# A shifted-window attention block: x transposed on 64x64 array tiles, the deviation spread from a step-zero stationary, the residual of tiles 1 to 5 split over ScalarE and GpSimd

## The chip, the cores and the metric

The kernel runs on one core of a Trainium2 chip. The metric is device time in microseconds (us) of one execution, as a median of runs. In the profile the engines are PE (TensorE, with PEld for its weight loads), DVE (VectorE), ACT (ScalarE), POOL (GpSimd) and SP (SyncE). All data are float32 apart from the row maxima, which are handed on in bfloat16.

## What is computed

Input x has 16 images of 64 channels and 16x16 pixels. One block of a shifted-window transformer is computed, with window 8, shift 4, 8 heads of 8 channels, and 256 hidden channels:

```
xn = layer_norm_over_channels(x) * g1 + b1
w  = windows of 8x8 of roll(xn, (-4, -4))
a  = softmax(q k^T / sqrt(8)) v           # per window and head, q, k, v = w in_w^T + in_b
y  = x + roll back(windows back((a out_w^T + out_b) proj_w^T + proj_b))
z  = layer_norm_over_channels(y) * g2 + b2
out = y + fc2(gelu(fc1(z)))
```

## The kernel before, in words

The work is cut into 8 tiles of two images each; a tile is 128 partitions (two groups of windows, `w`, with 64 channels or 64 pixels each) by 256 columns. The program is written engine by engine, with an instruction order made by hand and semaphores between the engines; no scheduler moves anything. After a start-up each engine runs rounds, `slot(t)` for t = 0 to 7 (on TensorE round 0 is `first_slot`). "Round t" below is that slot. In round t TensorE does the scores of tile t+1 and the transposed scores of tile t in one interleaved group (`scores_both`, L362), half w = 0, then `shift_scores` (L382, subtracts the row maxima), the projections of tile t+3 (`project_qk` L290, `project_v` L301), the weighing of the values of the second half of tile t-1 (`weigh_values` L401) and `project_out(t-2)` (L419); then `scores_both` for w = 1, `shift_scores`, `x_transpose(t+4)` (L277), `y_spread(t-3)` (L441), `weigh_values(t, 0)` and `y_sum(t-2)` (L432), which sums y and its square over channels. In the last two rounds `y_spread` stands in the first half, ahead of `shift_scores`. Behind the rounds come the products of the hidden layer, `fc1` and `fc2`, with the last spreads between them.

VectorE finds the row maxima (`find_max` L640, two per round, one for each half of the scores of tile t+1), scales and transposes the attention, adds the residual (`residual` L684), and makes the variance (`ln2_var` L692) and the scaled z (`ln2_scale` L709) of the second norm. ScalarE does the exponentials (`exponentiate` L915), copies q, k and v out of PSUM (`copy_qk` L884, `copy_v` L898), copies the transposed x (`copy_xn` L878), squares y (`square_y` L927) and the mean (`square_mean` L943). GpSimd spreads the maxima (`spread_max` L1043), takes deviations by a power (`ln1_rstd`, `ln2_rstd` L1052) and widens the deviation of y to 128 columns (`ln2_widen` L1059), which TensorE then transposes. For the tiles in `SPLIT` (L228), 3 and 4, the residual is done in two steps, `bias_y` (L921) on ScalarE out of PSUM into `y_part`, and an addition on GpSimd (`residual` L1067); those are worked on in rounds 5 and 6.

PSUM has `ps_s` and `ps_t` (scores, two banks each), `ps_m` (projections and transposed x, two banks), `ps_u` (weighed values) and `ps_o` (out projection and sums of y). The transposed scores of both halves of a tile use `ps_t`, apart from the second half of tiles 5, 6 and 7, which uses `ps_m` (L225). So in rounds up to 4 `scores_both(t+1, 0, t, 0)` waits for the exponential of the second half of tile t-1:

```
if k + w >= 1 and scores_t_bank(k, w) is ps_t:
    pe.wait_ge(probs_done, 2 * k + w - (k > TILES - 3))
```

ScalarE's round has this order, each waiting in turn:

```
exponentiate(t, 0); copy_qk(t + AHEAD); copy_v(t + AHEAD)
bias_y(t - 2)            # tiles in SPLIT
square_y(t - 2)
exponentiate(t, 1); copy_xn(t + AHEAD + 1); square_mean(t - 2)
```

Of the kernel before, what the change touches and what calls it, by code (L numbers as in the profile page):

```python
# [9 lines left out]
ALU = mybir.AluOpType  # L10
# [9 lines left out]
P = 128  # L20
# [28 lines left out]
def swin_block_kernel(nc, x_tok_d, x_ch_d, early_d, ident_d, late_d, out_d):  # L49
    ctx = ExitStack()  # L50
    with ctx:
# [69 lines left out]
        y_var = sb("y_var", [P, BLK, 32])  # L121
        rstd2 = sb("rstd2", [P, BLK, 2])
        rstd2_x = sb("rstd2_x", [P, 2, BLK, P])
        z_all = sb("z_all", [P, ALL])
# [72 lines left out]
        y_rstd_done = sem("y_rstd_done")  # L197
        y_rstd_wide = sem("y_rstd_wide")
        y_rstd_spread = sem("y_rstd_spread")
# [27 lines left out]

        SPLIT = (TILES - 5, TILES - 4)  # L228

# [3 lines left out]
        def spread_bank(k):  # L233
            if k < TILES - 4:
                return ps_m[:, 1, :]
            return (ps_u[:, 0, 0:], ps_u[:, 0, TOK:], ps_o[:, 0, 0:], ps_o[:, 0, TOK:])[k - TILES + 4]

# [34 lines left out]
        def _(pe):  # L272
# [4 lines left out]
            def x_transpose(k):  # L277
                if k == 0:
                    pe.wait_ge(x_first_scaled, 1)
                    pe.wait_ge(ident_loaded, 16)  # L280
                else:
                    pe.wait_ge(x_scaled, k)
                if k >= 1:
                    pe.wait_ge(v_copied, 2 * k)
                for n in range(BLK):
                    ins = nc.tensor.transpose(ps_m[:, 0, n * P:(n + 1) * P],  # L286
                                              xhat[:, k % 2, n * P:(n + 1) * P], ident)
                ins.then_inc(x_transposed, 1)

            def project_qk(k):  # L290
                pe.wait_ge(xn_copied, k + 1)
                if k >= 2 * AHEAD + 1:
                    pe.wait_ge(z_done, k - 2 * AHEAD)
                for w in range(2):
                    r = slice(C * w, C * w + C)
                    for s in range(2):
                        ins = nc.tensor.matmul(ps_m[C * s:C * s + C, w, 0:TOK], w_qkv[r, C * s:C * s + C],  # L297
                                               xn[r, k % 2, :], start=True, stop=True, tile_position=(C * w, C * s))
                ins.then_inc(qk_projected, 1)
# [38 lines left out]
            def scores_t_ready(k, w):  # L338
# [8 lines left out]
                if scores_t_bank(k, w) is ps_m:  # L347
                    pe.wait_ge(z_done, k - 3)
                    if k == TILES - 3:
                        pe.wait_ge(v_copied, 2 * TILES)  # L350
                    else:
                        pe.wait_ge(probs_done, 2 * k)
# [66 lines left out]
            def project_out(k):  # L419
# [4 lines left out]
                if k >= 1:  # L424
                    pe.wait_ge(y_var_row_done, k)
                for j in range(4):
                    u, c = j // 2, 32 * (j % 2)
# [13 lines left out]
            def y_spread(k):  # L441
                pe.wait_ge(y_rstd_wide, k + 1)
                if k < 2:
                    pe.wait_ge(v_copied, 2 * (k + 2 * AHEAD + 1))
                    if k == 1:
                        pe.wait_ge(z_done, 1)
                elif k < TILES - 4:
                    pe.wait_ge(probs_done, 2 * (k + 4))
                elif k == TILES - 4:
                    pe.wait_ge(sums_transposed, TILES)  # L450
                elif k == TILES - 2:
                    pe.wait_ge(y_var_done, TILES)
                for n in range(BLK):
                    ins = nc.tensor.transpose(spread_bank(k)[:, n * P:(n + 1) * P], rstd2_x[:, k % 2, n, :], ident)
                ins.then_inc(y_rstd_spread, 1)
# [74 lines left out]
            def slot(t):  # L530
# [5 lines left out]
                if t == 1:  # L536
                    x_transpose(AHEAD + 1)
                if t >= TILES - 2:
                    y_spread(t - AHEAD - 1)
                shift_scores(t, 0)  # L540
# [53 lines left out]
            fc1(1, 0)  # L594
            y_spread(TILES - 4)
            y_spread(TILES - 3)
# [16 lines left out]
        def _(dve):  # L613
# [95 lines left out]
            def ln2_scale(k):  # L709
                dve.wait_ge(y_rstd_spread, k + 2 if k in (TILES - 4, TILES - 2) else k + 1)  # L710
                nc.vector.tensor_tensor(z_all[:, tokens(k)].rearrange("q (j b i) -> q j b i", j=4, b=BLK),
                                        y_all[:, tokens(k)].rearrange("q (j b i) -> q j b i", j=4, b=BLK),
                                        spread_bank(k)[:, 0:TOK].rearrange("q (b j i) -> q j b i", j=4, b=BLK),
                                        op=ALU.mult).then_inc(z_done, 1)
# [62 lines left out]
            def slot(t):  # L777
                if AHEAD < t < TILES - 2:
# [5 lines left out]
                if t >= TILES - 2:  # L784
                    ln2_scale(t - AHEAD - 1)
                if t == 0:
# [76 lines left out]
            transpose_attn(TILES - 1)  # L863
            ln2_scale(TILES - 4)
            ln2_scale(TILES - 3)
# [11 lines left out]
        def _(act):  # L877
            def copy_xn(k):  # L878
                act.wait_ge(x_transposed, k + 1)
                if k >= 2:  # L880
                    act.wait_ge(v_projected, k - 1)
                nc.scalar.activation(xn[:, k % 2, :], ps_m[:, 0, 0:TOK], ACT.Copy).then_inc(xn_copied, 1)

# [135 lines left out]
        def _(pool):  # L1019
# [32 lines left out]
            def ln2_rstd(k):  # L1052
                pool.wait_ge(y_var_done, k + 1)
                if k >= 1:
                    pool.wait_ge(y_rstd_wide, k)
                nc.gpsimd.tensor_tensor(rstd2[:], y_var[:, :, 0:2],  # L1056
                                        minus_half[:].rearrange("q (n w) -> q n w", n=BLK), op=ALU.pow).then_inc(y_rstd_done, 1)

            def ln2_widen(k):  # L1059
                pool.wait_ge(y_rstd_done, k + 1)  # L1060
                if k >= 2:
                    pool.wait_ge(y_rstd_spread, k - 1)
                nc.gpsimd.tensor_scalar(rstd2_x[:, k % 2].rearrange("q w (u c) -> q w u c", u=2),  # L1063
                                        rstd2[:].unsqueeze(3).to_broadcast([P, BLK, 2, C]), 1.0, None,
                                        op0=ALU.mult).then_inc(y_rstd_wide, 1)

# [44 lines left out]
            for k in range(TILES - 3, TILES):  # L1111
                ln2_rstd(k)
                ln2_widen(k)

# [59 lines left out]
```

## Time and profile before

| | us |
|---|---|
| runs shown | 87.21 and 87.54, median 87.38 |
| the profiled execution | 87.30 |
| its span, first to last instruction | 85.5 |
| TensorE busy (92%) | 78.6 |
| VectorE busy (78%) | 66.8 |
| GpSimd busy (62%) | 53.2 |
| ScalarE busy (60%) | 51.0 |

The granted clock of TensorE was full speed (1.0) over the whole span. Durations below are of this one execution. Two views give a group of matmuls two figures: the timeline gives its first start and the length to its last end, which overlaps with the next group; the chain gives what it adds to the end of the group before it.

### The profile page before, as it was taken

The page shows a single profiled execution, that of the slowest core. Times are in us where ns is not written, and L with a number is a line of the kernel's source. Part 1 is how long each engine was busy: PE and PEld are TensorE (multiplying, and loading weights), DVE is VectorE, ACT ScalarE, POOL GpSimd, SP SyncE. Part 2 cuts the span into 40 slices and gives each one's busy share as a digit, 9 for nine tenths or more (in the row PEclk, how much of TensorE's full clock was granted, in tenths as well). Part 3 has the DMA queues.
Part 4 walks back from the last instruction along what each step waited for, and adds up shares of the span by engine and source line. Part 5 has one row for each costly group of instructions (what it writes and reads, how often), then busy time and mean ns, then how long its engine had stood idle before and what let it go on. Part 6 is the DMA issues. An engine that isn't in the chain of part 4 may idle for free.

```text
span 85.5 us, 3871 instructions
## 1 busy us (share of the span) xinstructions
PE 78.6 (92%) x1578; PEld 45.1 (53%) x1578; DVE 66.8 (78%) x216; ACT 51.0 (60%) x85; POOL 53.2 (62%) x64
## 2 busy tenths in 40 slices
PE   5997999986999999899999999999999999999950
PEld 5984748444756664664666555464464423333420
DVE  4999998989999979979989999999753954333250
ACT  0395898975468746768578366543697655625400
POOL 7988819994693980999696596996807054800000
PEclk9999999999999999999999999999999999999999
DMA  0999610111111111111111111000000000032142
GB/s 21 204 332 393 287 38 8 50 46 54 46 37 32 61 38 65 38 53 32 54 45 51 42 46 54 31 8 0 8 0 0 0 8 0 0 123 83 39 162 87
DMA packets 3617, 5.72 MB, mean 67 GB/s; under 512 B 1072, under 2 KB 1840, under 8 KB 3472
## 3 DMA queue, kind: packets, MB, share of 16 engines
q1 hardware_dynamic: 2736, 3.08, 11.1%
q10 hardware_dynamic: 864, 2.40, 7.9%
q8 instruction: 12, 0.20, 0.9%
q14 instruction: 5, 0.04, 0.2%
HBM read 2.66 MB, written 1.05 MB: 43 GB/s over the span
## 4 chain that ended last, share of the span: by engine, by line
PE 62%; DVE 24%; issue 8%; ACT 1%; DVEq 0%; ACTq 0%
PE ps_s L323 13%; PE ps_u L414 8%; PE ps_u L484 5%; DVE row_max L644 4%; PE ps_t L323 3%; DVE stats L624 3%; PE ps_t L468 3%; PE ps_m L297 3%; PE ps_t L397 3%; PE ps_s L468 2%; PE ps_o L428 2%; PE ps_m L286 2%; PE ps_o L484 2%; DVE sums L663 2%; DVE masked L820 2%
## 5 line engine op out<-in xcount | busy, mean ns | idle before, releaser
L1047 POOL TENSOR_TENSOR max_x<-max_t,early 128x512 bf16<-128x512 bf16 x14 | 14.7, 1047 | 9.3 <-DVE max_t L657 9.3
L644 DVE TENSOR_REDUCE row_max<-ps_s 128x16 f32<-128x1024 f32 x15 | 18.1, 1205 | 0.9 <-PE ps_s L323 0.6
L919 ACT ACTIVATE probs<-ps_t 128x1024 f32<-128x1024 f32 x13 | 13.3, 1024 | 8.8 <-PE ps_t L397 8.4
L323 PE MATMUL ps_s<-masked,qk 32*64 32x256 f32 x240 | 16.4, 386 | 1.6 <-DVE row_max L644 0.7
L323 PE MATMUL ps_t<-masked,qk 32*64 32x256 f32 x224 | 15.3, 387 | 0.0
L1056 POOL TENSOR_TENSOR rstd<-y_var,minus_half 128x4 f32<-128x4 f32 x8 | 8.3, 1032 | 6.9 <-DVE y_var L707 6.9
L323 PEld LDWEIGHTS ps_s<-masked,qk 32*64 32x64 f32 x240 | 8.1, 131 | 6.0 <-issue 2.5
L414 PE MATMUL ps_u<-probs,vz 128*32 128x64 f32 x512 | 10.5, 222 | 0.0
L414 PEld LDWEIGHTS ps_u<-probs,vz 128*32 128x32 f32 x512 | 7.9, 109 | 3.4 <-issue 3.0
L1032 POOL TENSOR_TENSOR rstd<-var,minus_half 128x4 f32<-128x4 f32 x8 | 8.5, 1062 | 1.0 <-DVE var L632 0.4
L663 DVE STREAM_TRANSPOSE sums<-ps_u 128x512 f32<-128x512 f32 x8 | 5.6, 703 | 2.8 <-PE ps_u L414 2.8
L323 PEld LDWEIGHTS ps_t<-masked,qk 32*64 32x64 f32 x224 | 7.3, 131 | 0.8 <-issue 0.4
L1063 POOL TENSOR_SCALAR rstd_x<-rstd 128x256 f32<-128x256 f32 x8 | 6.8, 856 | 0.7
L275 PE MATMUL ps_t<-zeros 128*128 128x128 f32 x32 | 6.3, 353 | 1.0 <-DVE zeros L818 1.0
L929 ACT ACTIVATE y_both<-y_both 128x256 f32<-128x256 f32 x8 | 3.3, 417 | 6.2 <-DVE y_both L689 3.9
L888 ACT ACTIVATE qk<-ps_m,b_qk 128x512 f32<-128x512 f32 x7 | 4.8, 685 | 2.9 <-PE ps_m L309 2.9
L1089 POOL MEMSET masked<- 128x2048 f32 x3 | 5.3, 1804 | 1.8 <-DVE row_max L644 1.8
L275 PEld LDWEIGHTS ps_t<-zeros 128*128 128x128 f32 x32 | 5.6, 258 | 1.1 <-DVE zeros L818 1.0
L910 ACT ACTIVATE vz<-ps_m 64x256 f32<-64x256 f32 x16 | 5.9, 371 | 0.2
L297 PE MATMUL ps_m<-xn,w_qkv 64*64 64x256 f32 x64 | 5.1, 391 | 0.2
L428 PE MATMUL ps_o<-attn,w_out 128*32 128x256 f32 x64 | 4.9, 380 | 0.2 <-DVE y_var_row L702 0.2
L484 PE MATMUL ps_u<-hidden,late 128*64 128x512 f32 (+1 forms) x24 | 4.9, 530 | 0.0
(114 smaller groups left out, 148.5 us busy)
## 6 DMA issues: line engine op xcount, KB each, us to landing
masked<-qk SPq DMA_DIRECT2D x54, 32.0 KB, 2.2
x_ch<-x_ch_d ACTq DMA_DIRECT2D x1, 1024.0 KB, 8.6
out_d<-result SPq DMA_DIRECT2D x3, 256.0 KB, 2.5
x_tok<-x_tok_d ACTq DMA_DIRECT2D x1, 512.0 KB, 6.7
late<-late_d ACTq DMA_DIRECT2D x1, 352.0 KB, 5.9
x_tok<-x_tok_d SPq DMA_DIRECT2D x2, 128.0 KB, 3.4
x_tok<-x_tok_d ACTq DMA_DIRECT2D x1, 256.0 KB, 5.5
out_d<-result SPq DMA_DIRECT2D x2, 128.0 KB, 2.3
```

What stands on the lines that cost most here:

```text
L275: nc.tensor.matmul(ps[:, 0, 0:P], zeros[:], zeros[:], start=True, stop=True)
L297: ins = nc.tensor.matmul(ps_m[C * s:C * s + C, w, 0:TOK], w_qkv[r, C * s:C * s + C], xn[r, k % 2, :], start=True, stop=True, tile_position ...
L323: return nc.tensor.matmul(ps[o:o + L, g, n * TOK:(n + 1) * TOK], qk[r:r + RG, b, w, t], masked[r:r + RG, b, :, w, t], start=(n == 0), stop ...
L414: ins = nc.tensor.matmul(u5[32 * h:32 * h + 32, w, n, :, g, :], vz[:, k % VB, w, n, SLOTS * g + h, :], probs[:, w, c:c + L], start=True, s ...
L484: ins = nc.tensor.matmul(fc2_bank(s, a)[C * w:C * w + C, 0, a:b], w_fc2_t[:, m * C:(m + 1) * C], hidden[:, s % 2, m, w, a:b], start=(m == ...
L644: nc.vector.tensor_reduce(row_max[:, w, 0:16], score_bank(k, w)[:].rearrange("q g (h j) -> q (g h) j", j=L), axis=AX.X, op=ALU.max).then_i ...
L663: nc.vector.transpose(sums[:].rearrange("q n r -> q (n r)"), ps_u[:, 0, :]).then_inc(sums_transposed, 1)
L919: nc.scalar.activation(probs[:, w, :], scores_t_bank(k, w)[:].rearrange("q g c -> q (g c)"), ACT.Exp).then_inc(probs_done, 1)
L1032: nc.gpsimd.tensor_tensor(rstd1[:, b, :], var1[:, b, :], minus_half[:], op=ALU.pow).then_inc(x_rstd_done, 1)
L1047: nc.gpsimd.tensor_tensor(max_x[:, k % 2, w, :].rearrange("q (n i) -> q n i", n=16), bf16_high(max_t[:, w, :]).unsqueeze(1).to_broadcast([ ...
L1056: nc.gpsimd.tensor_tensor(rstd2[:], y_var[:, :, 0:2], minus_half[:].rearrange("q (n w) -> q n w", n=BLK), op=ALU.pow).then_inc(y_rstd_done, 1)
L1063: nc.gpsimd.tensor_scalar(rstd2_x[:, k % 2].rearrange("q w (u c) -> q w u c", u=2), rstd2[:].unsqueeze(3).to_broadcast([P, BLK, 2, C]), 1. ...
```

## The change

It has three parts. First, `x_transpose` takes eight plain products of 64x64 against the identity, on the four 64x64 tiles of the array, in place of two transposes of 128x128; the result lies in both banks of `ps_m`, and `copy_xn` reorders it. Second, GpSimd's widening goes; `y_spread` multiplies a stationary read with step zero (one column of the deviation repeated 32 or 64 times) by the identity, and writes in the order of y into the second half of `ps_o` (or of `ps_u`); `ln2_scale` reads it straight. The spread stands in every round from 3 on, behind `weigh_values(t, 0)`, and the waits on `ps_m` become waits on `ps_o`. Third, `SPLIT` holds tiles 1 to 5, not 3 and 4.

```diff
-        SPLIT = (TILES - 5, TILES - 4)
+        SPLIT = (1, 2, 3, 4, 5)
...
         def spread_bank(k):
-            if k < TILES - 4:
-                return ps_m[:, 1, :]
-            return (ps_u[:, 0, 0:], ps_u[:, 0, TOK:], ps_o[:, 0, 0:], ps_o[:, 0, TOK:])[k - TILES + 4]
+            if k < TILES - 3:
+                return ps_o[:, 0, TOK:2 * TOK]
+            return (ps_u[:, 0, TOK:2 * TOK], ps_o[:, 0, 0:TOK], ps_o[:, 0, TOK:2 * TOK])[k - TILES + 3]
...
                 for n in range(BLK):
-                    ins = nc.tensor.transpose(ps_m[:, 0, n * P:(n + 1) * P],
-                                              xhat[:, k % 2, n * P:(n + 1) * P], ident)
+                    for u in range(2):
+                        r = slice(L * u, L * u + L)
+                        for w in range(2):
+                            c = n * P + C * w
+                            ins = nc.tensor.matmul(ps_m[C * w:C * w + C, u, n * L:(n + 1) * L],
+                                                   xhat[r, k % 2, c:c + C], ident[r, L * u:L * u + L],
+                                                   start=True, stop=True, tile_position=(L * u, C * w))
...
             def project_qk(k):
                 pe.wait_ge(xn_copied, k + 1)
-                if k >= 2 * AHEAD + 1:
-                    pe.wait_ge(z_done, k - 2 * AHEAD)
...
                 if scores_t_bank(k, w) is ps_m:
-                    pe.wait_ge(z_done, k - 3)
...
             def project_out(k):
...
+                if 2 <= k < TILES - 1:
+                    pe.wait_ge(z_done, k - 1)
...
             def y_spread(k):
-                pe.wait_ge(y_rstd_wide, k + 1)
...
+                pe.wait_ge(y_rstd_done, k + 1)
+                if k < TILES - 3:
+                    pe.wait_ge(y_done, k + 2)
+                elif k == TILES - 3:
                     pe.wait_ge(sums_transposed, TILES)
-                elif k == TILES - 2:
+                else:
                     pe.wait_ge(y_var_done, TILES)
-                for n in range(BLK):
-                    ins = nc.tensor.transpose(spread_bank(k)[:, n * P:(n + 1) * P], rstd2_x[:, k % 2, n, :], ident)
+                cols = 32 if k < TILES - 2 else C
+                for b in range(BLK):
+                    for c in range(0, P, cols):
+                        out = spread_bank(k)[c:c + cols].rearrange("q (j b i) -> q j b i", j=4, b=BLK)
+                        ins = nc.tensor.matmul(out[:, :, b, :],
+                                               rstd2[:, k % 2, b, c // C:c // C + 1].to_broadcast([P, cols]), ident,
+                                               start=True, stop=True, tile_position=(0, c))
...
-                if t >= TILES - 2:
-                    y_spread(t - AHEAD - 1)
...
-                if AHEAD <= t < TILES - 3:
+                weigh_values(t, 0)
+                if t >= AHEAD:
                     y_spread(t - AHEAD)
-                weigh_values(t, 0)
...
             fc1(1, 0)
-            y_spread(TILES - 4)
             y_spread(TILES - 3)
...
             def ln2_scale(k):
-                dve.wait_ge(y_rstd_spread, k + 2 if k in (TILES - 4, TILES - 2) else k + 1)
...
+                dve.wait_ge(y_rstd_spread, k + 2 if k == TILES - 2 else k + 1)
+                if k < TILES - 3:
+                    dve.wait_ge(y_msq_done, k + 2)
...
             for t in range(TILES):
                 slot(t)
+            ln2_scale(TILES - 4)
             ln2_var(TILES - 3)
...
-            def ln2_widen(k):
...
-                    ln2_widen(t - AHEAD)
```

In VectorE's rounds 6 and 7 `ln2_scale` moves from behind the first `find_max` to the opening of the round. The order of the instructions changes at three places as follows.

TensorE, the end of round 3, before: the scores of tile 4 and tile 3 (second half), the shift, x of tile 7, the spread of tile 0, the values, the sums of y, and the opening of round 4.

```order
L323 MATMUL ps_s<-masked,qk 64x256 x4
L323 MATMUL ps_t<-masked,qk 64x256 x4
L397 MATMUL ps_t<-max_x,minus_sel 64x512 x4
L286 MATMUL ps_m<-ident_sb,xhat 128x128 x2
L454 MATMUL ps_m<-ident_sb,rstd_x 128x128 x2
L414 MATMUL ps_u<-probs,vz 32x2x32 x16
L437 MATMUL ps_o<-y_both,early 32x128 x4
L323 MATMUL ps_s<-masked,qk 64x256 x4
```

The same place in the changed kernel:

```order
L324 MATMUL ps_s<-masked,qk 64x256 x4
L324 MATMUL ps_t<-masked,qk 64x256 x4
L397 MATMUL ps_t<-max_x,minus_sel 64x512 x4
L288 MATMUL ps_m<-ident_sb,xhat 64x64 x8
L414 MATMUL ps_u<-probs,vz 32x2x32 x16
L455 MATMUL ps_o<-ident_sb,rstd 32x4x32 x8
L439 MATMUL ps_o<-y_both,early 32x128 x4
L324 MATMUL ps_s<-masked,qk 64x256 x4
```

Two transposes have become eight products, and the spread stands behind the values and ahead of the sums.

ScalarE, from the end of round 2 to the opening of round 4: `probs` is written by the exponentials, `qk` and `vz` by the copies, `y_part` by the bias, `y_both` by the square, `xn` by the copy of x.

```order
 L947 ACTIVATE y_msq<-ps_o 128x64
 L919 ACTIVATE probs<-ps_t 128x1024
 L888 ACTIVATE qk<-ps_m,b_qk 128x512
 L910 ACTIVATE vz<-ps_m 64x32x8 x2
+L925 ACTIVATE y_part<-ps_o,b_out 128x256
 L929 ACTIVATE y_both<-y_both 128x256
 L919 ACTIVATE probs<-ps_t 128x1024
-L882 ACTIVATE xn<-ps_m 128x256
+L880 ACTIVATE xn<-ps_m 128x2x2x64
 L947 ACTIVATE y_msq<-ps_o 128x64
```

The bias comes in between the copy of v and the square, ahead of the second exponential.

GpSimd, rounds 3 and 4: `max_x` is the spread of the maxima, `rstd` the deviation of y, `rstd_x` its widening, `y_both` the residual.

```order
 L1047 TENSOR_TENSOR max_x<-max_t,early 128x512
 L1056 TENSOR_TENSOR rstd<-y_var,minus_half 128x4
-L1063 TENSOR_SCALAR rstd_x<-rstd 128x256
+L1061 TENSOR_TENSOR y_both<-y_part,x_ch 128x256
 L1047 TENSOR_TENSOR max_x<-max_t,early 128x512 x2
 L1056 TENSOR_TENSOR rstd<-y_var,minus_half 128x4
-L1063 TENSOR_SCALAR rstd_x<-rstd 128x256
+L1061 TENSOR_TENSOR y_both<-y_part,x_ch 128x256
```

The addition stands where the widening stood, ahead of the next spread of a maximum.

## Rows read from the trace of the kernel before

**Rows 1.** The page, part 4: shares of the chain that ended last, by engine.

```profile
PE 62%; DVE 24%; issue 8%; ACT 1%; DVEq 0%; ACTq 0%
```

**Rows 2.** Timeline of PE: start us, us, engine, line, operation, count, [idle before].

```profile
35.65 0.45 PE L323 MATMUL ps_s<-masked,qk 32*64 32x256 f32 x4 [0.31 <-ACT probs L919]
...
41.73 0.45 PE L323 MATMUL ps_s<-masked,qk 32*64 32x256 f32 x4
...
47.47 0.45 PE L323 MATMUL ps_s<-masked,qk 32*64 32x256 f32 x4
...
49.34 0.61 PE L428 MATMUL ps_o<-attn,w_out 128*32 128x256 f32 x8
50.05 0.45 PE L323 MATMUL ps_s<-masked,qk 32*64 32x256 f32 x4
```

**Rows 3.** The chain in order of time, rounds 2 and 3: start us, us, what.

```profile
33.61 0.41 DVE y_both L689
...
34.48 1.03 ACT probs L919
35.51 0.14 issue
...
37.54 0.23 PE ps_m L309 x16
...
38.35 0.43 PE ps_o L428 x8
...
40.18 0.37 PE ps_m L286 x2
...
40.56 0.44 PE ps_m L454 x2
...
41.58 0.22 PE ps_o L437 x8
```

**Rows 4.** Timeline of ACT, rounds 3 and 5.

```profile
37.16 1.02 ACT L919 ACTIVATE probs<-ps_t 128x1024 f32<-128x1024 f32 x1 [1.27 <-PE ps_t L397]
38.08 0.68 ACT L888 ACTIVATE qk<-ps_m,b_qk 128x512 f32<-128x512 f32 x1
38.65 0.77 ACT L910 ACTIVATE vz<-ps_m 64x256 f32<-64x256 f32 x2
...
40.23 1.02 ACT L919 ACTIVATE probs<-ps_t 128x1024 f32<-128x1024 f32 x1 [0.19 <-PE ps_t L397]
...
50.02 0.47 ACT L925 ACTIVATE y_part<-ps_o,b_out 128x256 f32<-128x256 f32 x1
51.67 0.42 ACT L929 ACTIVATE y_both<-y_both 128x256 f32<-128x256 f32 x1 [1.17 <-POOL y_both L1069]
51.99 1.00 ACT L919 ACTIVATE probs<-ps_m 128x1024 f32<-128x1024 f32 x1
```

**Rows 5.** Timeline of POOL, rounds 3 and 5.

```profile
39.65 0.86 POOL L1063 TENSOR_SCALAR rstd_x<-rstd 128x256 f32<-128x256 f32 x1
40.47 1.05 POOL L1047 TENSOR_TENSOR max_x<-max_t,early 128x512 bf16<-128x512 bf16 x1
...
50.91 0.72 POOL L1069 TENSOR_TENSOR y_both<-y_part,x_ch 128x256 f32<-128x256 f32 x1
```

**Rows 6.** The chain in order of time, from round 5 to the end.

```profile
52.23 0.43 PE ps_o L437 x8
...
57.60 0.43 PE ps_o L437 x8
...
67.65 0.71 DVE z_all L711 x2
...
74.29 0.71 PE ps_o L454 x4
```

**Rows 7.** Timeline of DVE, rounds 3 and 4: the scaling of the attention.

```profile
41.02 0.78 DVE L673 TENSOR_TENSOR attn_tok<-sums,recip 128x256 f32<-128x256 f32 x1
...
47.10 0.41 DVE L673 TENSOR_TENSOR attn_tok<-sums,recip 128x256 f32<-128x256 f32 x1
```

More of the change, by code:

```diff
@@ L121, in swin_block_kernel @@
         y_var = sb("y_var", [P, BLK, 32])
-        rstd2 = sb("rstd2", [P, BLK, 2])
-        rstd2_x = sb("rstd2_x", [P, 2, BLK, P])
+        rstd2 = sb("rstd2", [P, 2, BLK, 2])
         z_all = sb("z_all", [P, ALL])
@@ L197, in swin_block_kernel @@
         y_rstd_done = sem("y_rstd_done")
-        y_rstd_wide = sem("y_rstd_wide")
         y_rstd_spread = sem("y_rstd_spread")
@@ L441, in y_spread @@
             def y_spread(k):
-                pe.wait_ge(y_rstd_wide, k + 1)
[L443 to L449, printed above, removed]
+                pe.wait_ge(y_rstd_done, k + 1)
+                if k < TILES - 3:
+                    pe.wait_ge(y_done, k + 2)
+                elif k == TILES - 3:
                     pe.wait_ge(sums_transposed, TILES)
-                elif k == TILES - 2:
+                else:
                     pe.wait_ge(y_var_done, TILES)
-                for n in range(BLK):
-                    ins = nc.tensor.transpose(spread_bank(k)[:, n * P:(n + 1) * P], rstd2_x[:, k % 2, n, :], ident)
+                cols = 32 if k < TILES - 2 else C
[5 more added lines that the diff above has]
+                                               start=True, stop=True, tile_position=(0, c))
                 ins.then_inc(y_rstd_spread, 1)
@@ L709, in ln2_scale @@
             def ln2_scale(k):
-                dve.wait_ge(y_rstd_spread, k + 2 if k in (TILES - 4, TILES - 2) else k + 1)
-                nc.vector.tensor_tensor(z_all[:, tokens(k)].rearrange("q (j b i) -> q j b i", j=4, b=BLK),
-                                        y_all[:, tokens(k)].rearrange("q (j b i) -> q j b i", j=4, b=BLK),
-                                        spread_bank(k)[:, 0:TOK].rearrange("q (b j i) -> q j b i", j=4, b=BLK),
+                dve.wait_ge(y_rstd_spread, k + 2 if k == TILES - 2 else k + 1)
+                if k < TILES - 3:
+                    dve.wait_ge(y_msq_done, k + 2)
+                nc.vector.tensor_tensor(z_all[:, tokens(k)], y_all[:, tokens(k)], spread_bank(k),
                                         op=ALU.mult).then_inc(z_done, 1)
@@ L777, in slot @@
             def slot(t):
-                if AHEAD < t < TILES - 2:
+                if t > AHEAD:
                     ln2_scale(t - AHEAD - 1)
@@ L783, in slot @@
                     find_max(t + 1, 0)
-                if t >= TILES - 2:
-                    ln2_scale(t - AHEAD - 1)
                 if t == 0:
@@ L863, in _ @@
             transpose_attn(TILES - 1)
-            ln2_scale(TILES - 4)
             ln2_scale(TILES - 3)
@@ L881, in copy_xn @@
                     act.wait_ge(v_projected, k - 1)
-                nc.scalar.activation(xn[:, k % 2, :], ps_m[:, 0, 0:TOK], ACT.Copy).then_inc(xn_copied, 1)
+                nc.scalar.activation(xn[:, k % 2, :].rearrange("q (n u i) -> q u n i", n=BLK, u=2),
+                                     ps_m[:, :, 0:P].rearrange("q u (n i) -> q u n i", n=BLK),
+                                     ACT.Copy).then_inc(xn_copied, 1)
             def copy_qk(k):
@@ L1053, in ln2_rstd @@
                 pool.wait_ge(y_var_done, k + 1)
[L1054 to L1057, printed above, removed]
-            def ln2_widen(k):
-                pool.wait_ge(y_rstd_done, k + 1)
                 if k >= 2:
                     pool.wait_ge(y_rstd_spread, k - 1)
-                nc.gpsimd.tensor_scalar(rstd2_x[:, k % 2].rearrange("q w (u c) -> q w u c", u=2),
-                                        rstd2[:].unsqueeze(3).to_broadcast([P, BLK, 2, C]), 1.0, None,
-                                        op0=ALU.mult).then_inc(y_rstd_wide, 1)
+                nc.gpsimd.tensor_tensor(rstd2[:, k % 2], y_var[:, :, 0:2],
+                                        minus_half[:].rearrange("q (n w) -> q n w", n=BLK), op=ALU.pow).then_inc(y_rstd_done, 1)
             def residual(k):
@@ L1112, in _ @@
                 ln2_rstd(k)
-                ln2_widen(k)
 def kernel(**inputs):
```

## The prediction

> **What bounds the kernel now.** I read the page's share of the chain first: TensorE makes 62% of the chain that ends last, VectorE 24% [rows 1]. So what the change adds to or takes from TensorE counts nearly at full size where TensorE runs without a gap, and nothing where it waits. The second view was TensorE's timeline, for the length of a round (one `slot(t)`). The score pair that opens round 3 starts at 35.65, that of round 4 at 41.73, that of round 5 at 47.47 [rows 2]: round 3 takes 6.08 us, round 4 takes 5.74. The bracket at 35.65 is to be seen: TensorE had been idle 0.31 us until ScalarE's exponential was done.
>
> The chain in order of time says why. In round 2 it runs from VectorE's residual (33.61) to the exponential of the second half (34.48, 1.03 long) and 0.14 later to the scores [rows 3]. Between them ScalarE squares that residual, and as it works in order, `exponentiate(2, 1)` stood behind the square, which stood behind the residual. The next scores need it, because both halves of a tile use the one pair of banks `ps_t`. Whatever makes the residual late in rounds 2 to 4 therefore moves the next round. From round 5 on the second half goes to `ps_m`, and this tie is looser.
>
> ScalarE's own timeline gives its load [rows 4]. In round 3 it does the exponential at 37.16, q and k at 38.08, v at 38.65 for 0.77 (to 39.42), and at 40.23 the second exponential; the square lies between. There are only small holes in that stretch. In round 5 there are no copies, and there the split residual already runs: bias at 50.02 for 0.47, GpSimd's addition at 50.91 for 0.72 [rows 5], the square at 51.67 after a wait of 1.17, the exponential at 51.99 [rows 4].
>
> **The change part by part.** All is set against the profiled execution, 87.30 us (span 85.5 and 1.8 around it), 0.08 under the median 87.38.
>
> *x transposed in 64x64 tiles.* Two transposes of 128x128 go (0.37 on the chain, x2 records) and eight 64x64 products come. `project_v` is this very form, eight 64x64 products on the same four array tiles, x16 records, and takes 0.23 on the chain behind a group of the same shape [rows 3]. So 0.14 less where the neighbour has that shape; bounds: nothing and 0.14. Of the eight tiles, 0 and 1 stand in the start-up, where the first copy waits for the end of the group, which hardly moves; 2 and 3 lie beside VectorE's work; 6 and 7 fall into rounds 2 and 3, which end on ScalarE. Tiles 4 and 5 remain, one with neighbours of another shape: I take -0.2 for both together.
>
> One rule speaks against that tile shape. The Trainium skill (TensorEngine Tiling (Array Packing), section Restrictions and Gotchas) says that column tiling excludes the transpose mode for FP32, and its page TensorE: Matmul & The Clock Gate (section Terms) calls that mode four times faster; by them an estimate would be four times the array work on four tiles, thus 0.37 again, no gain, and a sum of 88.4. The trace shows the doubled records (x16 for eight against x2 for two) but 0.23 for the group, so here it does not bear the rule out.
>
> *The spread of the deviation.* Two transposes (0.44 in round 3 [rows 3]) become eight products of 128x32 with 128 columns, for tiles 0 to 5; four of 128x64 for tiles 6 and 7. A step-zero stationary is nowhere in the trace. From below: `y_sum`, four products of 128x32 with 128 columns, 0.22. From above: four transposes in one piece, 0.71 [rows 6]. Nearest is `project_out`, four products of 128x32 with 256 columns, as many columns in all: 0.43 [rows 3]. I take 0.43 each, no loss against 0.44. GpSimd's widening (0.86 [rows 5]) goes with it; GpSimd is not on the chain, so that is worth nothing by itself, but it frees GpSimd at 39.65, before the new residual is ready to start.
>
> *Where the spreads stand.* In rounds 3 and 4 the spread stays in place, behind the weighing of values and ahead of `y_sum`, and is hidden by the wait below. Rounds 5, 6 and 7 each get one in their second half: 3 x 0.43 = 1.29. Against that, rounds 6 and 7 lose the one in their first half (-0.44 in round 7; in round 6 VectorE's maximum is next late, so I count a third, -0.15). `y_sum` took 0.43 in rounds 5 and 6 against 0.22 in round 3 [rows 3, 6], because it waited for the square; the spread now covers that, -0.42. In round 5 the pair at 50.05 stood 0.10 behind the end of `project_out` (49.34 and 0.61 [rows 2]) for VectorE's maximum, which a later round meets in time: -0.10. Sum +0.18. The waits on the second half of `ps_o` are new: `y_spread(t-3)` stands behind `residual(t-2)`, with `y_sum`, which needs it anyway, and the next scores queued behind it; `project_out` behind `ln2_scale`, which VectorE does at the opening of the round, ahead of its first maximum; `ln2_scale` behind the squared mean, which `ln2_var` waited for already.
>
> *The residual of tiles 1, 2 and 5 moved to ScalarE and GpSimd.* VectorE loses 3 x 0.41. In rounds 3 and 4 ScalarE and GpSimd get a row of work that starts when the copy of v has ended and all of which the second exponential must wait for. From the opening of the scores: first exponential +1.51 (37.16 - 35.65); +0.92 to the q/k copy; +0.57 to v; +0.77 for v, which makes 3.77; bias 0.47, 4.24; GpSimd's addition 0.72, 4.96; square to exponential 0.32 (51.67 to 51.99), 5.28; two hand-overs of 0.04 (51.63 to 51.67), 5.36; the exponential 1.02 and its 0.14 to the scores, 6.52. ScalarE's instructions overlap by up to 0.1, so I take 6.45. TensorE's own work is shorter, so this becomes the length of the round: +0.37 in round 3 (6.08), +0.71 in round 4 (5.74), together +1.08. What is queued behind the waiting square is the exponential, the copy of x and the squared mean. Bounds: nothing, if it hides, and 1.22 with the 6.52. In round 7 the second exponential is wanted only behind two groups of `fc1`, and in rounds 5 and 6 the split ran before as well, so I count nothing there.
>
> *The end.* The spreads of tiles 4 and 5, a piece of four transposes, shrink to one, and VectorE scales one tile there instead of two (0.71 on the chain [rows 6]): -0.35, once. The last two spreads go from 0.71 to 2 x 0.43: +0.15. Together -0.2.
>
> Sum: -0.2 + 0.18 + 1.08 - 0.2 = +0.86, thus 88.16, said as 88.2.
>
> **The rivals.**
> *The ScalarE row hides.* For it: TensorE has a gapless round of 6 us. Against it: the bracket of 0.31 in rows 2, from the same tie with a shorter row. Then rounds 3 and 4 keep TensorE's pace, -0.15 and 0 for 1.08: 87.3 - 0.2 + 0.18 - 0.15 - 0.2 = 86.9, not slower than before.
> *VectorE was the bound.* With 24% of the chain, three residuals of 0.41 would come off in full: 87.3 - 1.23 - 0.4 = 85.7. Against it: in rounds 3 and 4 the next `find_max` waits for TensorE's scores anyway.
> *The spreads are dear.* If a step-zero stationary or eight small groups cost the 0.71 of the upper bound, four spreads outside rounds 3 and 4 and the two last cost 0.28 more each: 88.2 + 1.7 = 89.9. It decides from 0.6 each on.
> *GpSimd stops VectorE.* `attn_tok` took 0.78 at 41.02 while GpSimd worked on max_x (40.47 to 41.52), and 0.41 without such company [rows 5, 7]. Three more rounds with GpSimd's addition at 0.37 each, if VectorE were the one waited for: 88.2 + 1.1 = 89.3. Against it: VectorE has room where the exponential is late. The Trainium skill (SBUF — State Buffer, section SBUF: two separate sides) states it as a lock of a shared port that an operation with two SBUF inputs and a GpSimd operation hold in turn; by that rule, the trace agrees.
>
> **How the numbers follow.** Forecast 0.57; row hides 0.17; VectorE the bound 0.08; spreads dear 0.10; GpSimd in the way 0.08. The bounds of the spread alone (0.22 to 0.71, six of them) move the forecast by 1.3 down (six times 0.21) and 1.7 up, 86.9 to 89.9; leaving out the outer ends gives 86.6 to 89.4, the lower end taking in half of the way to 85.7. About 2% (1.75 us) is what a measurement of this kernel can tell from no change, so below 85.6 is faster: 0.05, from VectorE as the bound; above 89.1 is slower: 0.14, from the two cases at 89.9 and 89.3; within: 0.81.
>
> **What would show it.** Right: rounds 3 and 4 both near 6.45 from score pair to score pair, TensorE idle about 0.5 there until `exponentiate`, ScalarE's square waiting for GpSimd's sum; spread groups of about 0.43; x groups of about 0.23 to 0.33; one `ln2_scale` ahead of the next to last variance. Wrong: rounds 3 and 4 at 6 us or below with no wait on the exponential; spread groups over 0.6; VectorE's `attn_tok` over 0.7 in several rounds and TensorE waiting for its maximum. A time under 86.6 would mean that the tie through `ps_t` does not hold as I read it.

## The result and the profile after

The changed kernel took 89.94 us (median of 11 runs, 88.92 to 90.54) against 87.85 us for the kernel before (median of 10, 87.21 to 89.15): a ratio of 1.0204, 95% interval 1.0142 to 1.0265. The forecast was 88.2 us with a range of 86.6 to 89.4, so the time lies above the range. A kernel's runs fall into a fast and a slow state, and ratios compare fast with fast; two profiles, e1's (89.02 us against 87.59 to 88.84) and e4's (100.01 against 92.37 to 93.10), are of slow runs, so no cause rests on these two alone. The profiled execution of the changed kernel took 89.97 us with a span of 88.2; that of the kernel before took 87.30 with a span of 85.5. These two lie further apart (2.65 us of span) than the ratio says (2.0% of 87.85 is 1.8 us): what follows takes the pair of profiles apart, not the medians.

The page of the changed kernel (busy time, share of the span, instructions; then the two instruction queues; then the shares of the chain) answers to [rows 1]:

```profile
PE 80.6 (91%) x1786; PEld 48.3 (55%) x1786; DVE 66.9 (76%) x213; ACT 52.2 (59%) x88; POOL 48.8 (55%) x59
...
q8 instruction: 14, 0.23, 1.2%
...
PE 64%; DVE 16%; issue 11%; POOL 3%; ACT 2%; ACTq 0%; POOLq 0%
```

VectorE's share of the chain fell from 24% to 16%, yet nothing was won: the share of "issue", time in which an engine waits for nothing that the profile shows, grew, and so did that of GpSimd. TensorE's instructions went from x1578 to x1786.

Where the 2.65 us are is read from the round openings in TensorE's timeline, as in [rows 2]. The changed kernel's rounds 3, 4 and 5 open here:

```profile
35.65 0.45 PE L324 MATMUL ps_s<-masked,qk 32*64 32x256 f32 x4 [0.32 <-ACT probs L919]
...
42.24 0.45 PE L324 MATMUL ps_s<-masked,qk 32*64 32x256 f32 x4 [0.15 <-ACT probs L919]
...
49.26 0.45 PE L324 MATMUL ps_s<-masked,qk 32*64 32x256 f32 x4 [0.49 <-ACT probs L919]
```

Each round's length is the difference of two such starts; "end" is from the first `fc1` to the end of the span. The last column is the run e2 below, which is the changed kernel with the old transposes of x.

| stretch | before | after | difference | forecast | e2 |
|---|---|---|---|---|---|
| up to round 3 | 35.65 | 35.65 | 0.00 | x: -0.2 (tiles 4, 5) | 35.63 |
| round 3 | 6.08 | 6.59 | +0.51 | +0.37 | 6.59 |
| round 4 | 5.74 | 7.02 | +1.28 | +0.71 | 6.60 |
| round 5 | 5.11 | 5.45 | +0.34 | rounds 5 to 7: | 5.06 |
| round 6 | 5.38 | 5.89 | +0.51 | together | 5.28 |
| round 7 | 4.91 | 4.98 | +0.07 | +0.18 | 4.98 |
| end | 22.64 | 22.58 | -0.06 | -0.2 | 22.58 |

The row of work on ScalarE that was forecast is there. Its timeline in round 3, which answers to [rows 4]:

```profile
37.16 1.03 ACT L919 ACTIVATE probs<-ps_t 128x1024 f32<-128x1024 f32 x1 [1.27 <-PE ps_t L397]
38.09 0.68 ACT L888 ACTIVATE qk<-ps_m,b_qk 128x512 f32<-128x512 f32 x1
38.66 0.77 ACT L910 ACTIVATE vz<-ps_m 64x256 f32<-64x256 f32 x2
39.45 0.47 ACT L925 ACTIVATE y_part<-ps_o,b_out 128x256 f32<-128x256 f32 x1
40.77 0.42 ACT L929 ACTIVATE y_both<-y_both 128x256 f32<-128x256 f32 x1 [0.84 <-POOL y_both L1061]
41.09 1.01 ACT L919 ACTIVATE probs<-ps_t 128x1024 f32<-128x1024 f32 x1
```

And GpSimd's addition, in its own timeline:

```profile
40.00 0.73 POOL L1061 TENSOR_TENSOR y_both<-y_part,x_ch 128x256 f32<-128x256 f32 x1 [0.43 <-ACT y_part L925]
```

Bias, GpSimd's addition (the bracket of 0.84), square, exponential, and then the scores at 42.24: from the first exponential to the next opening it is 5.08 us, and from 44.18 to 49.26 in round 4 again 5.08. The forecast had 4.94.

But round 4 is not 6.59 long. Its first scores, instead of 1.05 us, take 1.48, and the timeline shows a group that is stretched without any bracket:

```profile
42.24 0.45 PE L324 MATMUL ps_s<-masked,qk 32*64 32x256 f32 x4 [0.15 <-ACT probs L919]
42.27 0.45 PE L324 MATMUL ps_t<-masked,qk 32*64 32x256 f32 x4
42.48 0.42 PE L324 MATMUL ps_s<-masked,qk 32*64 32x256 f32 x4
42.53 0.40 PE L324 MATMUL ps_t<-masked,qk 32*64 32x256 f32 x4
42.69 0.85 PE L324 MATMUL ps_s<-masked,qk 32*64 32x256 f32 x5
43.12 0.45 PE L324 MATMUL ps_t<-masked,qk 32*64 32x256 f32 x4
...
51.69 0.83 PE L324 MATMUL ps_s<-masked,qk 32*64 32x256 f32 x5
...
56.38 0.40 PE L397 MATMUL ps_t<-max_x,minus_sel 64*64 64x512 bf16 x1 [0.21 <-issue]
...
59.58 0.62 PE L455 MATMUL ps_o<-ident_sb,rstd 128*32 128x128 f32 x16
60.25 0.43 PE L439 MATMUL ps_o<-y_both,early 128*32 128x128 f32 x8
```

"x5 0.85" where its neighbours have "x4 0.45" is a stop of some 0.4 us in the middle of products for which no releaser is shown. There are such stops in round 3's second scores (hidden under the wait for the exponential), in the first scores of round 4, in the second scores of round 5 (51.69), and twice in round 6: at 56.38, and ahead of `y_sum` at 60.25, which starts 0.67 behind the spread where it does so at 0.44 or 0.45 in rounds 3 to 5. Counted over TensorE's records (loads, products and semaphore instructions in order of their start), they stand at records 1730, 1986, 2498, 2754 and 3010: the 194th of a stretch of 256 each time. The instruction queue q8 brings 16 KB packets, 14 for 3657 records here, 12 for 3241 before, so one for about 256 records. In the kernel before no group in these rounds has a stop of this size.

That gave the theory to test: two separate costs, ScalarE's row (from the split) and stops of TensorE's instruction stream (from the x products, 224 records more), each with a rival.

### The profile page after: what moved, and what is told of

Its sections match the earlier page's. It is cut to its first block, busy times and chain, and to the rows that moved or that the text cites. A ratio compares the mean times of both kernels' runs of the same rounds, so it can differ in the third digit from the quotient of the medians.

```text
span 88.2 us, 4283 instructions
## 1 busy us (share of the span) xinstructions
PE 80.6 (91%) x1786; PEld 48.3 (55%) x1786; DVE 66.9 (76%) x213; ACT 52.2 (59%) x88; POOL 48.8 (55%) x59
## 3 DMA queue, kind: packets, MB, share of 16 engines
HBM read 2.66 MB, written 1.05 MB: 42 GB/s over the span
## 4 chain that ended last, share of the span: by engine, by line
PE 64%; DVE 16%; issue 11%; POOL 3%; ACT 2%; ACTq 0%; POOLq 0%
PE ps_s L324 13%; PE ps_u L414 7%; PE ps_u L487 5%; PE ps_s L471 4%; PE ps_t L324 3%; DVE stats L624 3%; PE ps_t L471 3%; PE ps_o L430 3%; DVE row_max L644 3%; PE ps_o L455 3%; PE ps_t L397 3%; PE ps_m L298 3%; PE ps_m L471 2%; ACT probs L919 2%; PE ps_o L487 2%
## 5 line engine op out<-in xcount | busy, mean ns | idle before, releaser
L324 PE MATMUL ps_s<-masked,qk 32*64 32x256 f32 x240 | 17.6, 387 | 2.0 <-ACT probs L919 1.0
L324 PEld LDWEIGHTS ps_s<-masked,qk 32*64 32x64 f32 x240 | 8.7, 131 | 7.2 <-issue 3.9
L1061 POOL TENSOR_TENSOR y_both<-y_part,x_ch 128x256 f32<-128x256 f32 x5 | 3.6, 729 | 5.6 <-ACT y_part L925 5.6
L397 PE MATMUL ps_t<-max_x,minus_sel 64*64 64x512 bf16 x44 | 4.9, 398 | 0.2 <-issue 0.2
```

What stands on the lines that cost most here:

```text
L324: return nc.tensor.matmul(ps[o:o + L, g, n * TOK:(n + 1) * TOK], qk[r:r + RG, b, w, t], masked[r:r + RG, b, :, w, t], start=(n == 0), stop ...
L397: ins = nc.tensor.matmul(t, minus_sel[r:r + L, 4 + g, :], max_x[r:r + L, k % 2, w, :], start=False, stop=True, skip_group_check=True, tile ...
```

## The experiments

All ratios are to the kernel before, with 95% intervals; spans and rounds are of the profiled execution of each.

**e1: the split back to tiles 3 and 4.**

```diff
-        SPLIT = (1, 2, 3, 4, 5)
+        SPLIT = (3, 4)
```

> The changed kernel with the split put back to tiles 3 and 4; all else as changed. It asks what the split alone costs. Theory A (the row copy of v, bias, GpSimd's addition, square, exponential sets the length of rounds 3 and 4): round 3 falls from 6.59 to about 6.1, round 4 from 7.02 to about 6.2, the square follows VectorE's residual without a wait on GpSimd, and the time falls by 1.0 to 1.4 us against the changed kernel, ratio to the kernel before about 1.006 to 1.010. Theory B (TensorE's stops inside groups of products, 0.4 us each in rounds 3 to 6, are the whole cost): rounds 3 and 4 keep their length within 0.3 and the ratio stays above 1.015.

Ratio 1.0025 (0.9958 to 1.0091), span 87.2. Round 3 is 5.93 us (35.80 to 41.73) instead of 6.59. Beside the other two parts the split accounts for about 1.8% of the time. Three of the stops are still there, one of them 1.1 us long in round 6, again at the 194th record of 256:

```profile
54.31 0.41 PE L397 MATMUL ps_t<-max_x,minus_sel 64*64 64x512 bf16 x3
55.41 0.40 PE L397 MATMUL ps_t<-max_x,minus_sel 64*64 64x512 bf16 x1 [0.70 <-issue]
```

**e8: the split alone, on the kernel before.**

```diff
-        SPLIT = (TILES - 5, TILES - 4)
+        SPLIT = (1, 2, 3, 4, 5)
```

> The kernel before, with the residual split in tiles 1 to 5 and nothing else changed (the widening stays on GpSimd, ahead of the addition). Theory of ScalarE's row: round 3 is 6.58 (as in the run with x as before) plus 0.4 to 0.5, since the addition on GpSimd waits for the widening's end at 40.47 instead of starting at 40.00; round 4 is 6.58; before they were 6.08 and 5.74: +1.0 and +0.8, 87.3 us of span, ratio 1.018 to 1.024, no stops of TensorE inside a group. Rival (the split costs only together with the changed products): 1.000 to 1.008.

Ratio 1.0226 (1.0169 to 1.0284), span 87.8. Rounds 3 and 4 are 7.06 and 6.59 us, against 7.0 to 7.1 and 6.58 expected, without any stop. The row can be read in ScalarE's timeline; the widening makes its wait 1.32 where it was 0.84:

```profile
39.46 0.47 ACT L925 ACTIVATE y_part<-ps_o,b_out 128x256 f32<-128x256 f32 x1
41.25 0.42 ACT L929 ACTIVATE y_both<-y_both 128x256 f32<-128x256 f32 x1 [1.32 <-POOL y_both L1069]
41.57 1.00 ACT L919 ACTIVATE probs<-ps_t 128x1024 f32<-128x1024 f32 x1
```

So the split costs by itself what the row says in these two rounds, and the rival (only together with the changed products) falls. The ratio holds more than the row of the changed kernel: 0.47 of round 3 is the widening, which the change takes away, and round 7 grew by 0.65 (5.56 for 4.91), which no run takes apart.

**e2: the changed kernel with the transposes of x as before** (and the plain copy of them).

```diff
...
-                                                   xhat[r, k % 2, c:c + C], ident[r, L * u:L * u + L],
-                                                   start=True, stop=True, tile_position=(L * u, C * w))
+                    ins = nc.tensor.transpose(ps_m[:, 0, n * P:(n + 1) * P],
+                                              xhat[:, k % 2, n * P:(n + 1) * P], ident)
```

> The changed kernel with the transposes of x as before (two of 128x128 for each tile, and the plain copy behind them); spread and split as changed. TensorE's program has 224 records fewer (48 products, 96 passes with as many weight loads, and the rest from the two-record transposes). Theory A (the ScalarE row is the whole cost): no change within 0.3 us, ratio 1.017 to 1.023. Theory B (the longer program makes its code arrive late: stops of 0.3 to 0.6 us in TensorE every 256 records): most of the stops in rounds 3 to 6 go, the time falls by 0.6 to 1.2 us, ratio 1.007 to 1.013. In both, the groups of x take about 0.36 in place of 0.28 to 0.40.

Ratio 1.0102 (1.0065 to 1.0138), span 86.7. No stop over 0.2 us is left in rounds 3 to 6; rounds 3 and 4 are 6.59 and 6.60:

```profile
35.63 0.45 PE L319 MATMUL ps_s<-masked,qk 32*64 32x256 f32 x4 [0.31 <-ACT probs L912]
42.22 0.45 PE L319 MATMUL ps_s<-masked,qk 32*64 32x256 f32 x4 [0.46 <-ACT probs L912]
48.82 0.45 PE L319 MATMUL ps_s<-masked,qk 32*64 32x256 f32 x4 [0.48 <-ACT probs L912]
```

Both openings now show the wait for the exponential in full. The x products cost 1.4 us of span here, 1.0% in the medians, though the group itself is no longer than the transposes were.

**e5: the spread alone** (e2's and e1's edits together).

> The changed kernel with the old 128x128 transposes of x and the residual split in tiles 3 and 4 only: of the three parts the spread alone is left. Theory (the split's row costs about 1.8% and the stops of TensorE's instruction stream, which the x products bring about, about 1%): ratio to before 0.99 to 1.00, rounds 3 and 4 at 6.0 to 6.1 and 5.6 to 5.8 us, no stop inside a group in rounds 3 to 6. By my sum: +0.18 for three spreads, -0.2 at the end: 1.000. Rival (the spreads cost more than was read, so that their products and not the split make the loss): 1.005 to 1.015.

Ratio 1.0009 (0.9953 to 1.0066), span 86.5: no difference clear of noise. Rounds 3 and 4 are 6.07 and 5.92 us; the second lies above the 5.6 to 5.8 expected. The expectation of no stop missed too: one of 0.35 us stands at record 2242, the 194th again. Against e2 the split costs 0.9% here.

**e3: the spread by four products of 128x64** in tiles 0 to 5 too, 96 records fewer.

```diff
-                cols = 32 if k < TILES - 2 else C
+                cols = C
```

> The changed kernel with the spread of tiles 0 to 5 in four products of 128x64 in place of eight of 128x32: the same array time (two column groups in place of four, half as many products), 96 records fewer. Theory of dear spreads by work: the groups keep 0.44 and nothing changes within 0.2 us. Theory of late code: the stops in rounds 4 to 6 get shorter, -0.2 to -0.7 us. If 64-wide columns are worse in themselves, the groups rise over 0.5 each and the time by 0.2 to 0.4.

Ratio 1.0254 (1.0181 to 1.0327), span 88.0. The spread took longer: from its start to that of `y_sum` 0.58 to 0.59 us, against 0.44 in the changed kernel: over 0.5, as expected if 64-wide columns are worse in themselves. The other expectation came true beside it: of the stops that of record 1730 is left (0.66 us), and those in rounds 4 to 6 are gone. Rounds 4 to 6 became shorter by 0.83 together, rounds 3 and 7 longer by 0.61.

```profile
53.78 0.66 PE L455 MATMUL ps_o<-ident_sb,rstd 128*64 128x128 f32 x8
54.37 0.43 PE L439 MATMUL ps_o<-y_both,early 128*32 128x128 f32 x8
```

**e4: the instruction stream moved by extra waits**, already met, in TensorE's start-up.

```diff
+            for _ in range(72):
+                pe.wait_ge(zeros_set, 1)
-            warm_up(8)
+            warm_up(4)
...
```

(Further on 20, 16 and 32 such waits more.)

> The changed kernel with waits that are already met added in TensorE's start-up, where it idles, and four warm-up products fewer there: net 54 records more ahead of round 1, no work added behind. Theory of late code, delivered in blocks of 256 records: the stops inside groups stand 54 records earlier in the program than in the changed kernel (about 0.5 us earlier in each round, so in another group), 256 records apart as before; the time moves by at most 0.6 either way, as a stop falls on a place where TensorE waits anyway or not. Rival (the stops come from the work there: the masks' transfers, or the groups of scores themselves): they stay in the same groups and the time does not move by over 0.2.

Ratio 1.0581 (1.0498 to 1.0664), span 98.2. The time was expected to move by 0.6 us at most, and that missed. The run answers nothing on the stops: in the profiled execution TensorE starts at 4.91 us, and up to 28.7 its score products follow each other at 0.43 us a step where the changed kernel has 0.22, while the clock row reads 1.00 in both. Why they did, and how much of the 5.8% it makes, stays open. In e6 and e7 the start-up is left busy.

**e6 and e7: the stream moved by 48 and by 96 records**, by narrow warm-up products instead of wide ones.

```diff
+            def warm_up_narrow(products):
+                for _ in range(products):
+                    nc.tensor.matmul(ps_t[0:32, 0, 0:C], zeros[:, 0:32], zeros[:, 0:C], start=True, stop=True)
...
-            warm_up(8)
+            warm_up_narrow(16)
+            warm_up(4)
```

(e7: `warm_up_narrow(32)` and no `warm_up(8)`.)

> The changed kernel, of whose first eight warm-up products four are replaced by 16 narrow ones (zeros by zeros, nothing that the kernel uses): 48 records more of TensorE ahead of all its work, in about the same time. Theory of the instruction stream (blocks of 256 instructions that arrive late): the stops stay at record 194 of every 256 and so move to work 48 records earlier: the second round's values product at 37.95, the y_sum group at 41.69, the values product at 50.90, the scores at 54.81 (times of the changed kernel's trace), and the first scores of rounds 4 and 5 lose theirs of about 0.4 us. Rival (the stop belongs to the scores themselves, through the masked keys' reads or SBUF traffic): the first scores of rounds 4 and 5 keep it. Time, by either: 0.985 to 1.01 of the changed kernel.

> As e6, with all eight warm-up products replaced by 32 narrow ones: 96 records more ahead of the work. Theory of the instruction stream: stops at record 194 of 256 again, now in project_qkv's products at 37.49, the values product at 41.15, the second scores of round 5 at 50.00, the spread at 54.17. Rival: the first scores of rounds 4 and 5 keep them. Time: 0.985 to 1.01 of the changed kernel.

e6: ratio 1.0275 (1.0219 to 1.0331), span 88.0. The first scores of round 4 and the scores of round 5 (in the changed kernel the second ones, not the first) have no stop, and record 1986, now in the `y_sum` of round 3, has one, as expected:

```profile
42.65 0.85 PE L443 MATMUL ps_o<-y_both,early 128*32 128x128 f32 x8
43.56 0.45 PE L328 MATMUL ps_s<-masked,qk 32*64 32x256 f32 x4
...
43.80 0.42 PE L328 MATMUL ps_s<-masked,qk 32*64 32x256 f32 x4
```

The other three expected places have none. Rounds 3, 4 and 5 are 6.59, 6.58 and 5.06 us, as in e2. From the opening of round 3 to the first `fc1` it is 28.47 us against 29.93 in the changed kernel and 28.51 in e2; round 3 opens 1.32 later, since the narrow warm-up costs the start-up that much, so the total gains nothing: by the two ratios 1.007 of the changed kernel, within the 0.985 to 1.01 expected. e7: ratio 1.0377 (1.0317 to 1.0437), span 89.7, 1.017 of the changed kernel and above what was expected; start-up 2.55 us later. Its stops are at records 1730, 1986 and 2242, in the v projection, the weighing of values and `project_out`; the first two were expected there, the third was not, and two that were expected did not come. The timeline shows the stops of 1986 and 2242:

```profile
43.27 1.03 PE L418 MATMUL ps_u<-probs,vz 128*32 128x64 f32 x32
...
48.37 0.40 PE L434 MATMUL ps_o<-attn,w_out 128*32 128x256 f32 x1 [0.31 <-issue]
```

The stops keep their record and change the product in which they stand. That they belong to the scores or to their data is refuted. The packed traces, which hold the packets of q8 one by one, show what the stops have in common: in all runs, from 20 us on, each stop over 0.2 us at a 194th record ended 1.27 to 1.55 us after the newest packet had landed. In the two kernels with 3241 records (before and e8), no 194th record there came sooner than 1.63 us after a landing, and none has a stop. Some records that came as early elsewhere passed without one. The count, the moves and the landings together show a stop as TensorE waiting for its next block of code.

The Trainium skill (Runtime: NRT & Kernel Launch, section Instruction fetch mechanics) says that an engine's instructions come in blocks of 16 KiB, 256 instructions, on a DMA queue of its own. The trace agrees: 14 packets with 0.23 MB on q8, and stops a multiple of 256 records apart. The section also calls the crossing of a block mostly hidden; here the measurement decides, 0.2 to 0.7 us a stop (1.1 once, in e1), and none in the kernel before.

**e9 to e11: the square behind the second exponential** in the rounds of split tiles, to take GpSimd's wait out of the row; e9 with x as before, e10 with the x products, e11 as e9 with the 128x64 spread.

```diff
-                if tile_ok(t - 2):
+                if tile_ok(t - 2) and t - 2 not in SPLIT:
                     square_y(t - 2)
                 exponentiate(t, 1)
+                if t - 2 in SPLIT:
+                    square_y(t - 2)
```

> As e2 (the changed kernel with the old transposes of x), and in the rounds of tiles whose residual is split ScalarE takes the exponentials of the second half ahead of the square of y. Nothing else is moved. Theory of ScalarE's row: the wait of 0.84 for GpSimd's addition and the square's 0.33 leave the path to the next scores, which TensorE's own work then sets: round 3 falls from 6.59 to 6.05 to 6.2 us, round 4 from 6.60 to 5.7 to 5.9, the span from 86.7 to 85.3 to 85.7, ratio to the kernel before 0.990 to 1.002. Rival (the rounds are long for another reason, such as GpSimd's chain to the next tile's max_x, which the trace of e2 shows at 40.67 instead of 40.47): rounds 3 and 4 stay within 0.2 of 6.6, ratio 1.005 to 1.012.

> The changed kernel with its own x products, and ScalarE's order as in e9. Theory (row and instruction stream are two separate costs): rounds 3 and 4 lose the row's 0.4 to 0.8 each, but the denser rounds leave the code less time, so that stops at record 194 of 256 stay, at 0.4 to 1.1 us each: ratio 1.003 to 1.016, span 86.3 to 87.4, over that of e9 by 1.0 to 1.6. Rival (the stops came from the row's shift of the work and vanish with it): within 0.3 us of e9.

> As e9, with the spread by 4 products of 128x64 instead of 16 of 128x32 (tiles 0 to 5): 96 records fewer in the program (in the rounds 24 a tile, from 3433 towards the 3241 of the kernel before). Theory: no stop inside a group, the spread group as long as before (0.43 to 0.5 us, since e3 gained nothing by it), so within 0.4 us of e9 where e9 shows no stop, and faster by its stops where it shows some. Ratio to the kernel before 0.988 to 1.000. Rival (many small products are what the spread costs): the group falls to 0.25 us or less and the span by 0.6 us or more.

e9 went against my theory: ratio 1.0261 (1.0174 to 1.0347), span 88.4. Rounds 3 and 4 fell only from 6.59 and 6.60 to 6.41 and 6.40, and rounds 5 to 7 grew from 5.06, 5.28 and 4.98 to 5.85, 5.79 and 5.69. ScalarE's and TensorE's timelines in round 4 say why:

```profile
46.62 1.02 ACT L912 ACTIVATE probs<-ps_t 128x1024 f32<-128x1024 f32 x1 [0.31 <-PE ps_t L392]
47.53 0.41 ACT L922 ACTIVATE y_both<-y_both 128x256 f32<-128x256 f32 x1
```

```profile
48.09 0.43 PE L434 MATMUL ps_o<-y_both,early 128*32 128x128 f32 x8 [0.18 <-ACT y_both L922]
```

The exponential is earlier and the wait for GpSimd is gone, but `y_sum` waits for the square, and the next scores are queued behind `y_sum` on TensorE; they open at 48.44. In rounds 5 to 7 `y_sum` starts 1.12 behind the spread where e2 has 0.44. The next round needs both the square and the exponential, in either order, so the row is longer than the one wait in it. What the rival gave as lengths came about in rounds 3 and 4 (its ratio, 1.005 to 1.012, did not), but its reason (GpSimd's max_x) is not what these rows show.

e10: ratio 1.0310 (1.0241 to 1.0379), span 89.4, with stops at records 1474, 1730 and 1986. The spans lie 1.0 us above e9's, as expected, and the second cost is additional there; the medians lie 0.5 apart, with overlapping intervals, and the totals missed with e9's. e11: 1.0253 (1.0196 to 1.0309), span 88.4, as e9, with no stop in either; the 0.988 to 1.000 expected missed too.

**e12: the spread alone, by four products of 128x64**, what remains when the split and the x products are taken away.

> As e5 (the spread alone of the three parts), with 4 products of 128x64 instead of 16 of 128x32 in tiles 0 to 5: 96 records fewer, of which the rounds had 24 a tile. It is the version of the three parts that is left when the split and the x products are taken away, and the one that could beat both kernels. Theory (e5's one stop, 0.35 us at record 2242, goes; the spread group keeps its 0.44): span 85.9 to 86.3, ratio to before 0.993 to 1.001, no stop inside a group in rounds 3 to 6. Rival (spreads are made dear by their many products): span 85.3 or less, ratio 0.982 to 0.992.

Ratio 1.0073 (1.0034 to 1.0111), span 87.0, slower than expected. e5's stop is gone, but the spread takes 0.59 instead of 0.44, as in e3. No version that was run beats the kernel before clear of noise.

## Why the prediction was wrong

**The step that failed** is the first part of the sum: x was costed at -0.2 for tiles 4 and 5, and the term for the instructions that it adds was put at nothing, without a reason. In the chain of the changed kernel the groups of tiles 4 and 5 read

```profile
24.49 0.39 PE ps_m L288 x16
...
28.74 0.39 PE ps_m L288 x16
```

where the transposes had 0.37: no gain, and round 3 opens at 35.65 in both kernels. The neighbour of the same shape at 0.23 [rows 3] was the wrong measure. And the 224 extra records brought the stops: round 4 +0.42, round 5 +0.39, round 6 +0.61 over e2, together 1.4 us. The rule of the Trainium skill that I weighed and set aside (TensorEngine Tiling (Array Packing), section Restrictions and Gotchas: no FP32 transpose mode on column tiles) led, with the price of that mode, to an estimate of 0.37 and no gain. The trace agrees with that time; whether the missing mode is its reason, no run shows. The doubled records (x16 against x2) stood in the prediction, as a matter of array time alone.

**Rounds 3 and 4 set by ScalarE's row: the mechanism was right, its size was 0.29 short.** Without stops they are 6.59 and 6.60 (e2), forecast 6.45 each: +1.37 where +1.08 was said. From first exponential to the next opening it is 5.08, not 4.94: 0.07 of that was taken off for overlaps, which steps counted from start to start already hold, and most of the rest lies in the hand-over from the bias (ended 39.92) to the addition (40.00), 0.08 where 0.04 was taken. The bound of 1.22 was passed too. e8 shows the same row without the other parts, and e9 adds that the square counts as well, not only the exponential.

**The spread** was right in price in the rounds (0.44 against 0.43); at the end it takes more, 0.57 on the chain at 69.65. Rounds 5 to 7 together, without stops, came to -0.08 where +0.18 was said.

**The end** gave -0.06 for -0.2. VectorE does scale one tile there instead of two (0.38 at 70.36 for the 0.71 of [rows 6]), and from the fourth `fc1` to the fifth the time fell from 1.87 to 1.63. The last two spreads took 0.93 from their start to the next group against 0.71, +0.22 for +0.15, which ate it. The first spread of the end did not get shorter for `y_sum`: it starts 0.64 ahead of it, as before 0.65.

**Added up**: 0 for x, +1.37, -0.08 and -0.06 make +1.23 (forecast +0.86), and the stops 1.42 more: 2.65, the difference of the spans. Of the 1.8 us by which the median lies above the forecast, 0.55 is its base: it was built on one execution of 87.30 us, while the paired median of the kernel before is 87.85.

**The rivals**: the row did not hide; VectorE was not the bound, although its `attn_tok` took 1.00 and 0.85 in two rounds beside GpSimd (off the chain, as argued); the spreads were not dear at 128x32. None of the four contained the instruction stream. In the medians the costs do not simply add: the x products cost 1.0% beside the split (e2) and 0.2% without it (e1 against e5), the split 1.8% beside the x products (e1) and 0.9% without them (e2 against e5), each ratio with an interval of 0.4 to 0.7% either way. How long a stop gets, and which blocks come late, stays open; of the four places expected for e6 one was met.

## What to carry to other kernels

Count what a change adds to an engine's instruction stream, not only its array time: eight small products in place of two large ones can cost nothing in their own group and, in this kernel, some 0.4 us each time a block of code was late, somewhere else. When work moves to an engine that is idle on average, follow the row in order, with every hand-over, to the next instruction that needs its end; the idle share says nothing about that. And a stop in the middle of a group with no releaser is told apart from a data wait by moving the stream: if it keeps its place in the count and changes its product, look at the packets of the instruction queue; here each such stop ended at the same short time after a landing.

## What was unexpected of the hardware

TensorE's code arrival shows as stops of 0.2 to 0.7 us (once 1.1) at the 194th record of a stretch of 256, in seven of the ten programs with 3433 or more records, and in none of the four with 3337 or fewer. A spread in four products of 128x64 took 0.59 us where eight of 128x32 took 0.44 for the same columns a product.
